# Attention outputs normalised head by head along the rows with VectorE shuffles, instead of token by token after transposes

## What was changed

All of the 32 columns beside V hold a denominator now (16 copies, scaled by 1/16). VectorE takes the reciprocal of the whole output of a group (128x512), copies each head's 16 output rows to both halves of its 32 partitions with one stream shuffle, spreads the reciprocal over 32 partitions with another, and multiplies. ScalarE converts the upper half to fp16 (`upper`, with a scale per partition that is 0 for the lower half), and GpSimd subtracts: 128 rows then hold high parts negated or plain and remainders, in one set per group, with `ow` laid out to match. The transposes, the copies to SBUF ahead of them and the split on ScalarE and VectorE are gone; `project` has 16 matmuls as before. VectorE's loop over batches is unrolled.

```diff
-            pool.memset(vaug[:, :, :, HD:HD + 1], 1.0)
+            pool.memset(vaug[:, :, :, HD:VW], 1.0 / HS)
...
+            def mix(b, g):
+                if b > 0 and g == 0:
+                    pool.wait_ge(y_out, 32 * b)
+                pool.wait_ge(upper_done, NG * b + g + 1)
+                pool.tensor_tensor(mixed[:, g, :], normed[:, g % 2, :], upper[:, :], ALU.subtract).then_inc(mix_done, 1)
             def body(b, more, ahead):
                 for q in range(EARLY, EXPS):
                     causal(b, q)
+                    if q in (21, 29):
+                        mix(b, q // 8 - 2)
+                for g in (2, 3):
+                    mix(b, g)
...
-            def take_oT(b, g):
-                act.wait_ge(pv_done, NG * b + g + 1)
+            def take_upper(b, g):
+                act.wait_ge(norm_done, NG * b + g + 1)
                 if g >= 1:
-                    act.wait_ge(o_full, NG * b + g)
-                act.activation(oT[:, :], OUT[:, g % 2, :], ACT.Copy).then_inc(oT_out, 1)
+                    act.wait_ge(mix_done, NG * b + g)
+                act.activation(upper[:, :], normed[:, g % 2, :], ACT.Copy, scale=upper_lanes[:, 0:1]).then_inc(upper_done, 1)
...
                     exp_step(b, q)
-                    if q >= 16 and q % 8 == 0:
-                        take_oT(b, q // 8 - 2)
+                    if q in (20, 28):
+                        take_upper(b, q // 8 - 2)
...
-                take_oT(b, NG - 2)
-                take_oT(b, NG - 1)
+                take_upper(b, NG - 2)
...
-                        if e == 1 and gap == 0:
-                            act.wait_ge(xres_in, 16 * (b + 1))
-                            for k in range(KD):
-                                act.wait_ge(mT_full, KD * b + k + 1)
-                                act.activation(mhi[:, k, :], aux[:, k, :], ACT.Copy, scale=HS).then_inc(m_hi, 1)
+                        if e == 0 and gap == 1:
+                            take_upper(b, NG - 1)
...
+            def denominators(b, g):
+                dve.wait_ge(pv_done, NG * b + g + 1)
+                if g >= 1:
+                    dve.wait_ge(orec_spread, NG * b + g)
+                dve.reciprocal(orec[:, :], OUT[:, g % 2, :]).then_inc(orec_done, 1)
+                if g >= 1:
+                    dve.wait_ge(norm_done, NG * b + g)
+                dve.stream_shuffle(aux[:, 0, :], OUT[:, g % 2, :], TWICE).then_inc(o_read, 1)
             def normalise(b, g):
-                o = aux[:, 0, :].rearrange("p (c w) -> p c w", w=VW)
-                dve.wait_ge(o_full, NG * b + g + 1)
-                dve.reciprocal(orec[:, :], o[:, :, HD]).then_inc(orec_done, 1)
                 dve.wait_ge(orec_done, NG * b + g + 1)
-                dve.tensor_tensor(merged[:, :, 4 * HD * g:4 * HD * (g + 1)].rearrange("p t (h d) -> p t h d", h=4),
-                                  o[:, :, 0:HD].rearrange("p (t h) d -> p t h d", h=4),
-                                  orec[:, :].rearrange("p (t h) -> p t h", h=4).unsqueeze(3).to_broadcast([P, NT, 4, HD]),
-                                  ALU.mult).then_inc(norm_done, 1)
+                dve.stream_shuffle(orec_all[:, :], orec[:, :], DENOMINATOR).then_inc(orec_spread, 1)
+                dve.wait_ge(orec_spread, NG * b + g + 1)
+                dve.wait_ge(o_read, NG * b + g + 1)
+                if g >= 2:
+                    dve.wait_ge(mix_done, NG * b + g - 1)
+                dve.tensor_tensor(normed[:, g % 2, :], aux[:, 0, :], orec_all[:, :], ALU.mult).then_inc(norm_done, 1)
...
                 for q in range(EARLY, EXPS):
-                    if q >= 16 and q % 8 == 4:
+                    if q >= 16 and q % 8 == 1:
+                        denominators(b, q // 8 - 2)
                         normalise(b, q // 8 - 2)
                     if more:
                         for name in STEP_FILLS[q]:
                             task(b + 1, name)
+                denominators(b, NG - 2)
                 normalise(b, NG - 2)
                 for e in range(UNITS):
                     for gap in range(3):
-                        if e == 1 and gap == 0:
-                            for k in range(KD):
-                                dve.wait_ge(m_hi, KD * b + k + 1)
-                                dve.scalar_tensor_tensor(out=mlo[:, k, :], in0=aux[:, k, :], scalar=HS, in1=mhi[:, k, :],
-                                                         op0=ALU.mult, op1=ALU.subtract).then_inc(mT_out, 1)
+                        if e == 0 and gap == 0:
+                            denominators(b, NG - 1)
                         if gap == 1:
                             silu(b, e)
                             if e == 0:
...
-            with dve.Fori(0, B - 2) as b:
-                body(b, True, True)
-            body(B - 2, True, False)
-            body(B - 1, False, False)
+            for b in range(B):
+                body(b, b < B - 1, b < B - 2)
...
                     if g >= 2:
-                        pe.wait_ge(oT_out, NG * b + g - 1)
+                        pe.wait_ge(o_read, NG * b + g - 1)
...
-            def outputs_by_token(b, g):
-                pe.wait_ge(oT_out, NG * b + g + 1)
-                if g >= 1:
-                    pe.wait_ge(norm_done, NG * b + g)
-                for t in range(NT):
-                    last = nc.tensor.transpose(aux[:, 0, t * P:(t + 1) * P], oT[:, t * P:(t + 1) * P], id32[:, :])
-                last.then_inc(o_full, 1)
-            def merged_by_head(b, more):
-                if more:
-                    pe.wait_ge(aux_out, aux_no(b + 1, "v23"))
-                pe.wait_ge(norm_done, NG * (b + 1))
-                for k in range(KD):
-                    for t in range(NT):
-                        last = nc.tensor.transpose(aux[:, k, t * P:(t + 1) * P], merged[:, t, k * P:(k + 1) * P], id32[:, :])
-                    last.then_inc(mT_full, 1)
...
             def project(b):
-                pe.wait_ge(mT_out, KD * (b + 1))
+                pe.wait_ge(mix_done, NG * (b + 1))
                 for t in range(NT):
-                    for k in range(KD):
-                        for part in (mhi, mlo):
-                            mm(out_t[t], part[:, k, t * P:(t + 1) * P], ows[:, k, :],
-                               start=(t % 2 == 0 and k == 0 and part is mhi), stop=False, skip_group_check=True)
+                    for g in range(NG):
+                        mm(out_t[t], mixed[:, g, t * P:(t + 1) * P], ows[:, g, :],
+                           start=(t % 2 == 0 and g == 0), stop=False, skip_group_check=True)
...
                         values(b, q // 8 - 1, q // 2 % 4)
-                    if q >= 16 and q % 8 == 3:
-                        outputs_by_token(b, q // 8 - 2)
...
                     values(b, NG - 1, j)
-                    if j == 1:
-                        outputs_by_token(b, NG - 2)
...
-                        if e == 0 and gap == 1:
-                            outputs_by_token(b, NG - 1)
...
-                        if e == 1 and gap == 0:
-                            merged_by_head(b, more)
```

More of the change, by code:

```diff
@@ L44 @@
 VW = 32
+TWICE = [i % HD for i in range(HP)]
+DENOMINATOR = [HD] * HP
 AUX = ["xT", "qk0", "qk1", "qk2", "qk3", "cT", "v01", "v23", "kT01", "kT23", "qT01", "qT23", "m01", "m23"]
@@ L86, in layer @@
 def layer(nc, x, qw, kw, vw, ow, gate_w, w_gate, w_up, w_down, sw_gate, sw_up, sw_down,
-          cos_t, sin_t, eye16, eye32, eyebig, above_t, keep_t, out):
+          cos_t, sin_t, eye16, eye32, eyebig, above_t, upper_t, out):
     with ExitStack() as ctx:
@@ L119, in layer @@
         hlo = sb("hlo", [P, 4, S], F16)
[L120 to L126, removed]
+        normed = sb("normed", [P, 2, S], F32)
+        osb = sb("osb", [P, NT, D], F32)
+        mixed = osb[:, :, :].rearrange("p t d -> p (t d)").bitcast(F16).rearrange("p (g s) -> p g s", g=NG)
+        orec = sb("orec", [P, S], F32)
+        orec_all = sb("orec_all", [P, S], F32)
+        upper = sb("upper", [P, S], F16)
+        upper_lanes = sb("upper_lanes", [P, 1], F32)
+        ow16 = sb("ow16", [P, NG, D], F16)
+        ows = sb("ows", [P, NG, D], F16)
         qkvw = sb("qkvw", [P, KD, 3 * D], F16)
@@ L131, in layer @@
         above = sb("above", [P, P], F16)
-        keep = sb("keep", [P, P], F32)
         cos = sb("cos", [P, NT, HD], F32)
@@ L136, in layer @@
         cT = sb("cT", [E, S], F32)
-        gw32, gwn, gjunk = (merged[:, t, :] for t in range(3))
+        gw32, gwn, gjunk = (normed[:, t // 2, (t % 2) * D:(t % 2 + 1) * D] for t in range(3))
         gwT = sb("gwT", [P, 2, KD, E], F16)
@@ L163, in layer @@
         wrec = sb("wrec", [P, NT], F32)
-        orec = sb("orec", [P, NT * 4], F32)
         psum = ctx.enter_context(nc.psum_tensor("psum", [P, 8, 512], F32))
@@ L192, in layer @@
         s2_full, exp_done, masked = sem("s2_full"), sem("exp_done"), sem("masked")
-        pv_done, oT_out, o_full, orec_done, norm_done = (
```

(14 more changed lines are left out.)

## The program it belongs to

```python
xn  = layernorm(x)                                   # x: 8 batches, 512 tokens, 256 wide, fp16
attn = softmax(causal(rope(xn@qw) @ rope(xn@kw).T / 16)) @ (xn@vw)     # 16 heads of 16
attn_out = merge_heads(attn) @ ow                    # fp32
moe = sum over 16 experts of c[n,e] * (silu(xn@w_gate[e]) * (xn@w_up[e])) @ w_down[e]   # top 8 by sigmoid
moe += (silu(xn@sw_gate) * (xn@sw_up)) @ sw_down     # shared expert
out = x + attn_out + moe
```

## Baseline

| | |
|---|---|
| time, median of 3 | 843.84 us (843.55 to 849.18) |
| profiled execution, its own time / its span | 844.45 us / 842.7 us |
| busy, us (share of the span) | PE 764.9 (91%), VectorE 576.7 (68%), ScalarE 457.3 (54%), GpSimd 489.7 (58%) |
| one attention stage, 458 to 491 us: busy of 33.00 us | PE 31.07, VectorE 22.18, ScalarE 28.99, GpSimd 19.51 |
| the expert stage, 507 to 555 us: busy of 48.00 us | PE 48.00, VectorE 39.17, ScalarE 15.50, GpSimd 31.46 |
| the whole period, 458 to 554 us: busy of 96.00 us | PE 91.78, VectorE 72.23, ScalarE 53.12, GpSimd 56.94 |

### Profiler output for the unedited kernel

How to read it: one execution, slowest core, us unless ns; L and a number is a source line. 1 busy time by engine, 2 the same in 40 slices (tenths; PEclk the granted TensorE clock), 3 DMA queues, 4 the chain that set the end, 5 groups by cost and what they waited for, 6 DMA issues and landing times.

```text
span 842.7 us, 17310 instructions
## 1 busy us (share of the span) xinstructions
PE 764.9 (91%) x6338; PEld 426.3 (51%) x6338; DVE 576.7 (68%) x1022; ACT 457.3 (54%) x719; POOL 489.7 (58%) x562
## 2 busy tenths in 40 slices
PE   3655989999999989999899989999899999998997
PEld 0421356645566356554566356653566456652564
DVE  5691577966789666966789666876779656850443
ACT  2694743398235953388334963378433982357432
POOL 4167346664666546664666636664466646664575
PEclk9855799999999999999999999999999999998999
DMA  8604111120121102120112102220111201211000
GB/s 212 185 1 173 42 31 70 58 94 2 50 98 52 51 0 100 50 100 2 50 50 100 51 0 70 80 77 24 49 51 56 81 2 50 100 57 32 1 1 26
DMA packets 25482, 50.05 MB, mean 59 GB/s; under 512 B 2912, under 2 KB 19184, under 8 KB 21360
## 3 DMA queue, kind: packets, MB, share of 16 engines
q1 hardware_dynamic: 25456, 49.73, 17.5%
HBM read 45.27 MB, written 4.46 MB: 59 GB/s over the span
## 4 chain that ended last, share of the span: by engine, by line
PE 68%; DVE 11%; ACT 10%; issue 8%; POOL 3%; ACTq 0%; DMA 0%; DVEq 0%; POOLq 0%
PE psum L855 20%; PE psum L839 13%; PE psum L847 12%; PE psum L806 7%; ACT probs L422 5%; PE psum L792 4%; DVE qkpad L583 3%; PE psum L767 3%; PE psum L764 3%; PE psum L818 2%; DVE act L611 2%; PE psum L730 1%; DVE st L507 1%; POOL act L332 1%; ACT oT L429 1%
## 5 line engine op out<-in xcount | busy, mean ns | idle before, releaser
L332 POOL TENSOR_TENSOR act<-act,cbc 128x512 f32<-128x512 f32 x136 | 172.4, 1268 | 208.9 <-DVE act L618 208.9
L437 ACT ACTIVATE act<-psum 128x512 f32<-128x512 f32 x136 | 81.2, 597 | 294.3 <-PE psum L839 294.2
L583 DVE TENSOR_REDUCE qkpad<-psum 128x4 f16<-128x512 f32 (+3 forms) x128 | 189.6, 1489 | 13.9 <-PE psum L767 13.8
L855 PE MATMUL psum<-wd,hhi 128*128 128x256 f16 x1088 | 186.6, 274 | 1.3 <-POOL hlo L336 1.3
L422 ACT ACTIVATE probs<-psum 128x1024 f32<-128x1024 f32 (+3 forms) x256 | 169.6, 709 | 28.5 <-PE psum L792 24.2
L323 POOL TENSOR_SCALAR_AFFINE_SELECT probs<-probs 128x256 f32<-128x256 f32 x256 | 116.8, 473 | 80.7 <-ACT probs L422 78.2
L336 POOL TENSOR_TENSOR hlo<-act,hhi 128x512 f16<-128x512 f32 x136 | 157.2, 1156 | 8.7 <-ACT hhi L443 8.7
L611 DVE SCALAR_TENSOR_TENSOR act<-act,psum 128x512 f32<-128x512 f32 x136 | 93.2, 686 | 88.4 <-ACT act L437 87.9
L855 PE MATMUL psum<-wd,hlo 128*128 128x256 f16 x544 | 148.3, 273 | 0.0
L839 PE MATMUL psum<-xnT,wg 128*128 128x512 f16 x544 | 139.9, 380 | 4.9 <-DVE act L611 4.6
L847 PE MATMUL psum<-xnT,wu 128*128 128x512 f16 x544 | 140.6, 381 | 0.0
(11 more groups left out here) (102 smaller groups left out, 707.1 us busy)
## 6 DMA issues: line engine op xcount, KB each, us to landing
cbc<-c_scratch SPq DMA_DIRECT2D x32, 1024.0 KB, 4.7
out_y<-mT SPq DMA_DIRECT2D x16, 256.0 KB, 2.3
xn<-in_L_attn_x SPq DMA_DIRECT2D x8, 256.0 KB, 3.3
cbc<-in_L_ffn_w_down SPq DMA_DIRECT2D x1, 2048.0 KB, 9.9
xres<-in_L_attn_x SPq DMA_DIRECT2D x8, 256.0 KB, 2.9
c_scratch<-cT SPq DMA_DIRECT2D x8, 32.0 KB, 1.6
qkvw<-in_L_attn_qw SPq DMA_DIRECT2D x1, 128.0 KB, 2.6
qkvw<-in_L_attn_kw SPq DMA_DIRECT2D x1, 128.0 KB, 2.5
```

The lines of the kernel that those rows point to most:

```text
L332: pool.tensor_tensor(a, a, cbc[:, e, :], ALU.mult).then_inc(h_done, 1)
L583: dve.tensor_reduce(qkpad[:, i, 4 * g:4 * g + 4, HD], max_banks(n, k)[:, :, 0:P * (i + 1)], AX_X, ALU.max).then_inc(max_done, 1)
L855: last = mm(out_t[t], h[:, e % 4, tok], wd[:, part, e, :], start=False, stop=(e == UNITS - 1 and h is hlo), skip_group_check=True)
```

## A guess before measuring

Bound by TensorE in the expert stage, TensorE and ScalarE in turn in attention; VectorE's longer queue was to add +15 us in seven batches (+105) and some +6 in the last: 955 us, 8 times in 10 between 925 and 985.

## On the chip

Slower: a run takes 12.1% more time than it did.

The changed kernel took 947.89 us (946.98 to 949.24), beside 843.69 us (median of four, 841.03 to 849.18) for the kernel before: a ratio of 1.1212, interval 1.1145 to 1.1279. It is slower by 104 us; the forecast was 955, in a range of 925 to 985.

A forecast was written before the change was run, and what follows sets the result against it.

The forecast's parts named there:

- The reciprocal's price: VectorE, attention stage: a 512-column reciprocal per group, about 3.3 us at 6.2 ns a column; called the deciding term.
- The shuffles and the multiplication: VectorE, attention stage: two shuffles and one multiplication per group, 0.75 us each, as the 128x512 tensor operation.
- VectorE's chain: VectorE's queue from ropes through groups to the expert stage's first silu, which begins at 509.3 instead of 492.65.
- the wait for group 2's values: Attention stage, after group 1: last exponentials and values come about 3 us after VectorE is done at 496.6, at 499.6.
- the ropes alone: VectorE's ropes, 475.69 to 486.03, less about 0.7 us for two small old normalisations: 9.7 us.
- The sum: Whole run: +15 us in seven batches, +105, and some +6 in the last, which has no ropes.
- The 1.7 us a batch: Where TensorE's transposes stood: about 1.7 us come back, set against the later first silu.
- the other side: VectorE: long reciprocal costs only 0.75 us, VectorE keeps up, about 3 us a batch saved, 820 us; faster by over 1%: 0.05.
- The removed transposes: TensorE's fp32 transposes go, 21.5 and 8.3 us over the run, some 3.7 us a batch, part on the chain of waits.

## Looking back

### Why the prediction was right, and where a step of it was not

The main cause is the reciprocal. It works on whole rows of 512 columns now, where the kernel before took it on 16 columns after the transpose, and it costs 3.35 us four times a batch in VectorE's queue. That queue, with the next batch's ropes in it, sets when the first silu of the expert stage can run. With the reciprocal replaced by a plain copy, and nothing else touched, the kernel took 869.8 us in place of 947.9: 78 of the 104 us. With the reciprocals alone added to the old kernel it took 887.3, 46 us more than the 841.05 of the old kernel beside it. The second cause is the place of ScalarE's conversions among the exponentials, with GpSimd's subtractions that follow them: moving both behind the exponentials was worth 23 to 28 us. With the reciprocal and the place both taken away the time was 846.9 us, 1.005 of the kernel before.

- **The reciprocal's price**, said to be 3.3 us from the slope between 16 and 64 columns: measured 3350 ns. Two short rows of the old trace were enough to price it. The Trainium skill's page "VectorE: DVE Perf Modes", section "First, the fixed hardware budget", says that the reciprocal is an iterative divide with a repeat count of 8. If each repeat were a cycle of the 0.96 GHz that this page of the Trainium skill specifies, a column would take 8.3 ns, an estimate from that page; the trace has 6.24 ns a column, and that decides.
- **The shuffles and the multiplication**, set at 0.75 us each: measured 692, 718 and 692 ns. The Trainium skill's page "VectorE: DVE Perf Modes", section "The TRN2 errata — SBUF-src ops pay a fixed extra latency per instruction", gives (N + 151) / 0.96 ns for an fp32 addition of two tensors, 691 at 512 columns; the trace agrees for the multiplication, and the shuffle in PSUM takes the same.
- **VectorE's chain**, said to finish group 1 some 20.9 us after the first rope and to reach the first silu 33.6 us after it: measured 20.8 (551.53 - 530.73) and 31.9. The chain was the right model because the queue is in order: the silu of this batch came behind the ropes of the next, three whole groups, and the reciprocal and first shuffle of the fourth. The last stretch was sized too long: the wait for group 2's values was set at 3 us and was 1.95, and groups 2 and 3 took 9.1 us instead of 9.7, as each shuffle and multiplication took 0.69 to 0.72 us and neighbours overlap by some 0.08 (one reciprocal starts at 558.74, before the multiplication ahead of it ends at 558.82). The old ropes were said to have two small normalisations among them; it was one, of 0.24 and 0.42 us, so its price of 0.7 and the 9.7 for the ropes alone stand.
- **The sum**, +15 us in seven batches and +6 in the last: from one copy of the expert stage's input to the next it was 684.2 / 7 = 97.7 us before and 779.4 / 7 = 111.3 after, so +13.6 a batch in seven; the last batch gained 5.0 and the start, which the forecast left out, 2.3. That makes 102.5 us, the difference of the two spans; the forecast was 111. The 1.7 us a batch that were to come back where the transposes stood had no row behind them: in the batch shown the first silu came 14.9 us later and the period grew by 13.9 (96.6 to 110.5), so 1.0 came back. The chain said too long and the return said too large partly cancel, which is luck. The first of the seven grew by 9.5 only, as its first silu stood 21.6 us behind the first rope already before; the other six grew by 14.3 on average.
- **The step that failed** is the one about the other side: if the reciprocal cost as little as other operations, "VectorE keeps up", 3 us a batch are saved, and the time is 820 us. The run with the copy is that case, and it took 869.8. VectorE had time to spare, but not at the moment: ScalarE still stood idle for 3.95 us ahead of its first conversion, with exponentials behind it, and TensorE's clock was 0.55 in the 8 us from 499. With the conversions (and the subtractions) moved behind the exponentials as well, 22.9 us more went: a wait in the middle of another engine's queue cost time here although the engine waited for had time to spare later. The clock can have added little in the batch that was read: ScalarE could not convert group 1 before VectorE had it ready at 505.57, it began at 506.40, and from 507 on the clock was 1.00, so at most some 0.8 us, an estimate. How much it added was not tested.
- **The removed transposes**, 29.8 us of TensorE's time, of which part was said to lie on the chain of waits: with both causes taken away the kernel took 846.9 us, still no faster than before. VectorE, which has two shuffles and a multiplication per group there, reached the first silu 19.4 us after the first rope instead of 17.0, 2.4 later, while the period grew by only 0.6 (97.7 to 688.6 / 7 = 98.4). That the missing transposes gave back the difference is read from these numbers; no run took the transposes out alone.

TensorE's low clock, which I had left out, did not decide: with 22 unused matmuls in its wait before the second gate, the gate ran in 1.03 us instead of 1.89 and the kernel took 945.1 us, 2.8 less. The low clock behind its earlier wait, 0.52, was not tried.

### What to carry to other kernels

Price a vector operation by its slope over columns, from two short rows of it in the old trace, before it is moved to a layout with more columns: the reciprocal adds 6.24 ns for each column and a multiplication of two tensors about 1 (260 ns at 64 columns, 692 at 512), which 255 ns at 16 columns does not show. Then write down the in-order queue of the engine that gets the work and see what stands behind it; here that was the first operation of the next stage. And keep a conversion that waits for a busier engine out from between the operations that feed the matrix engine: moving it behind them, with the subtractions that follow it, was worth 23 to 28 us here.

### What was not expected of the hardware

VectorE's product with the sine (128x256, two tensors in SBUF) took 0.76 us for a pair of them, but 1.92 us for the pair where GpSimd's subtraction of two SBUF tensors ran at the same time, and that subtraction took 1.59 us instead of 1.16; with the subtractions moved behind the ropes the sine products fell from a mean of 567 to 442 ns. The Trainium skill's page "GPSIMD Engine Reference", section "1. Specifications", names contention of the two engines in SBUF where VectorE has two SBUF inputs; these rows agree, though no run moved the subtractions alone.
